# Norms by halves, a staggered attention and one float32r product in an eight-core graph kernel

**Trace summary.** How to read it: one execution, slowest core, us unless ns; L and a number is a source line. 1 busy time by engine, 2 the same in 40 slices (tenths; PEclk the granted TensorE clock), 3 DMA queues, 4 the chain that set the end, 5 groups by cost and what they waited for, 6 DMA issues and landing times.

```text
span 512.4 us, 6474 instructions; the slowest of 8 cores (511.2 to 512.4 us)
## 1 busy us (share of the span) xinstructions
PE 495.3 (97%) x2326; PEld 406.2 (79%) x2326; DVE 293.5 (57%) x784; ACT 219.6 (43%) x453; POOL 37.2 (7%) x70
## 2 busy tenths in 40 slices
PE   6999999999999999999999999999998999899995
PEld 4788999899899898998998978888873446676884
DVE  6868545454565454744555579666666355613575
ACT  5733222212262221523222434665559836146764
POOL 0000000000120000300002103000001010200004
PEclk9999999999999999999999999999999999999998
DMA  7402111101102011011000000022003000010001
GB/s 169 142 9 75 41 42 41 42 1 42 41 5 59 21 42 43 0 42 41 1 1 1 0 0 2 1 66 99 1 4 99 1 0 1 2 42 1 0 1 41
DMA packets 15343, 16.16 MB, mean 32 GB/s; under 512 B 1104, under 2 KB 10960, under 8 KB 15312
## 3 DMA queue, kind: packets, MB, share of 16 engines
q1 hardware_dynamic: 15312, 15.76, 10.9%
HBM read 14.70 MB, written 0.52 MB: 30 GB/s over the span
## 4 chain that ended last, share of the span: by engine, by line
PE 89%; DVE 4%; ACT 3%; POOL 1%; issue 1%; DMA 1%; POOLq 0%; SPq 0%; DVEq 0%
PE banks L1357 16%; PE banks L1356 16%; PE banks L1355 16%; PE banks L1487 6%; PE banks L1489 6%; PE banks L1488 6%; PE banks L1595 5%; PE banks L1727 5%; PE banks L1384 4%; ACT wide L748 2%; PE banks L1350 1%; DMA adj_rows<-in_adj 1%; PE banks L1635 1%; PE banks L1752 1%; POOL rstd L428 1%
## 5 line engine op out<-in xcount | busy, mean ns | idle before, releaser
L1357 PE MATMUL banks<-Eh,Vl 128*128 128x384 f32 x192 | 64.3, 335 | 0.0
L1355 PE MATMUL banks<-Eh,Vh 128*128 128x384 f32 x192 | 64.3, 335 | 0.0
L1356 PE MATMUL banks<-El,Vh 128*128 128x384 f32 x192 | 64.2, 335 | 0.0
L1357 PE MATMUL banks<-Mh,xl 128*128 128x512 f32 x128 | 50.1, 391 | 0.0
L1355 PE MATMUL banks<-Mh,xh 128*128 128x512 f32 x128 | 50.1, 391 | 0.0
L1356 PE MATMUL banks<-Ml,xh 128*128 128x512 f32 x128 | 50.0, 391 | 0.0
L957 DVE TENSOR_TENSOR S<-banks,Cb 128x256 f32<-128x256 f32 x64 | 27.1, 423 | 37.3 <-PE banks L1357 37.3
L482 ACT ACTIVATE S2h<-S 128x512 fp32r<-128x512 f32 (+1 forms) x19 | 10.7, 565 | 80.5 <-DVE xn L959 80.5
L544 ACT ACTIVATE xn<-xn,znm,zrs 128x128 f32<-128x128 f32 x64 | 26.4, 483 | 34.6 <-DVE znm L932 34.6
L482 ACT ACTIVATE Vh<-banks 128x512 fp32r<-128x512 f32 x32 | 19.1, 598 | 45.5 <-PE banks L1357 45.4
L767 DVE TENSOR_TENSOR Vl<-banks,Vh 128x512 fp32r<-128x512 f32 x32 | 22.1, 691 | 27.7 <-ACT Vh L482 27.7
(11 more groups left out here) (240 smaller groups left out, 1056.7 us busy)
## 6 DMA issues: line engine op xcount, KB each, us to landing
xs<-in_x SPq DMA_DIRECT2D x16, 256.0 KB, 3.2
xsT<-in_xT SPq DMA_DIRECT2D x16, 256.0 KB, 3.5
LW<-in_lw SPq DMA_DIRECT2D x4, 512.0 KB, 7.7
adj_rows<-in_adj SPq DMA_DIRECT2D x4, 256.0 KB, 5.2
adjT<-in_adjT SPq DMA_DIRECT2D x1, 1024.0 KB, 10.4
adjm<-in_adj SPq DMA_DIRECT2D x1, 1024.0 KB, 6.9
spare<-xn SPq DMA_DIRECT2D x16, 32.0 KB, 1.9
early<-in_later SPq DMA_DIRECT2D x1, 384.0 KB, 9.3
```

The lines of the kernel that those rows point to most:

```text
L1355: pe.matmul(dst, lh, rh, start=(k == 0), stop=False)
L1356: pe.matmul(dst, lh, rl, start=False, stop=False)
L1357: mm = pe.matmul(dst, ll, rh, start=False, stop=(k == len(pairs) - 1))
```

**Starting point.**

| what | us |
|---|---|
| median of 3 runs | 514.38 |
| the profiled execution's own time | 514.48 |
| its span, slowest core | 512.4 |
| TensorE busy | 495.3 (97%) |
| VectorE busy | 293.5 (57%) |
| ScalarE busy | 219.6 (43%) |
| GpSimd busy | 37.2 (7%) |

**Computes.**

```python
x = layernorm(x + L0(x, adj))    # 8 Euler steps with adj
x = layernorm(x + L1(x, adj))    # GCN, batch norm, relu, second product, batch norm
x = layernorm(x + L2(x, adj))    # causal attention with adj as additive mask
x = layernorm(x + L3(x, adj))    # two graph products, then LSTMs over windows of 1, 2, 3, 4 steps

# L1
agg = einsum('nm,bmd->bnd', A_hat, x).reshape(-1, 128)
h   = relu(batchnorm(agg @ W1.T + b1, g1, be1))     # mean and variance over all 16 x 512 rows
out = batchnorm(h @ W2.T + b2, g2, be2)
```

**Change tried.** The batch norms' statistics of sequences 0 to 6 and 7 to 12 are aggregated while the pipeline still runs; the last aggregation reads two such parts (count, mean, count times variance) and the three last sequences. The scale of the two hidden halves is computed one half after the other. Epsilon is added by VectorE instead of GpSimd, here and in the layer norms. The beta of the second batch norm is added by TensorE into the bank of the layer norm's input. Layer norms go by halves of two row blocks. Attention's steps of sequence 0 and 1 are interleaved. The high parts of the adjacency for L3 are copied after `outputs` instead of ahead of it, and three fillers ahead of `outputs` are gone. The first skip length's product becomes three float32r products. The diff, cut to its core:

```diff
+FOLDS = ((0, 7), (7, 13))
+LAST = 13
+LW_SPLIT = 4
...
-            pool.wait_ge(s["bn_ag"], 2)
-            pool.tensor_scalar(bve[:, 0:2], bmv[:, 0:2, 1], EPS, None, ALU.add).then_inc(s["bn_ve"], 1)
-            pool.wait_ge(s["bn_ve"], 1)
-            pool.tensor_tensor(brs[:, 0:2], bve[:, 0:2], mhalf[:, 0:2], ALU.pow).then_inc(s["bn_rs"], 1)
+            def power(out_v, ve_v, s_ve, n, s_rs):
+                pool.wait_ge(s_ve, n)
+                pool.tensor_tensor(out_v, ve_v, mhalf[:, 0:ve_v.shape[-1]], ALU.pow).then_inc(s_rs, 1)
+            def batch_norm_scale(c):
+                pool.wait_ge(s["bn_ve"], c + 1)
+                pool.tensor_tensor(brs[:, c:c + 1], bve[:, c:c + 1], mhalf[:, 0:1], ALU.pow)\
+                    .then_inc(s["bn_rs"], 1)
+            for h in range(HT):
+                batch_norm_scale(h)
...
-            for n, (var, out_v) in enumerate((
-                    (mv, rstd), (mv2, rstd2))):
+            batch_norm_scale(HT)
+            for n, out_v in enumerate((rstd, rstd2)):
                 for b in range(OWN):
-                    inv_sqrt(out_v[:, b, :], (ve, ve2)[n][:, b, :], var[:, b, :, 1], EPS, s["l_ag"],
-                             OWN * n + b + 1, s["l_ve"], s["l_rs"])
+                    for half in range(2):
+                        at_ = slice(2 * half, 2 * half + 2)
+                        power(out_v[:, b, at_], (ve, ve2)[n][:, b, at_], s["l_ve"], 2 * (OWN * n + b) + half + 1,
+                              s["l_rs"])
...
+                        if b == B - 1:
+                            act.wait_ge(s["n_st"], HT * b + h + 1)
+                        elif b == B - 2 and h:
                             act.wait_ge(s["n_st"], HT * b + 1)
                         act.activation(y1[:, h, bass.ds(b, 1), :].rearrange("p b n -> p (b n)"),
...
-            act.wait_ge(s["n_agg"], B)
-            for k in range(NT):
-                copy(Th[:, k, :], adjT[:, k, :], "t_cp")
-            act.wait_ge(s["bn_sc"], 2)
...
+                    if t == 0:
+                        act.wait_ge(s["bn_sc"], 2 * (h + 1))
...
+            turned_second(0)
+            queries(0)
+            values(0)
+            turned_second(1)
+            exponents(0, 0, 1)
+            queries(1)
+            exponents(0, 1, NT)
+            exponents(1, 0, NT)
+            act.wait_ge(s["a_pt"], 1)
+            copy(pT[:, 0, 2, 0:256], ps[:, 2, 0:256], "a_pts")
+            values(1)
+            act.wait_ge(s["a_pt"], 2)
+            copy(pT[:, 1, 0, :], ps[:, 4, :], "a_pts")
+            copy(pT[:, 1, 2, 0:256], ps[:, 6, 0:256], "a_pts")
+            act.wait_ge(s["ld_lstm"], 16 * SKIPS)
+            copy(LWh, LW[:, 0, 0, :], "w_split")
+            for b in range(OWN):
+                for k in range(NT):
+                    act.wait_ge(s["a_x3"], NT * b + k + 1)
+                    copy(x3h[:, b, k * P:(k + 1) * P], xn[:, k, b, :], "k_hi")
...
-                    for h in range(HT) if b < B - 1 else (1, 0):
-                        if b == B - 1 and h:
-                            dve.wait_ge(s["n_w1"], B)
+                    for h in range(HT) if b != B - 2 else (1, 0):
+                        if b == B - 1:
+                            dve.wait_ge(s["n_w1"], HT * b + h + 1)
+                        elif b == B - 2 and h:
+                            dve.wait_ge(s["n_w1"], HT * (b + 1))
                         else:
                             dve.wait_ge(s["n_y1"], HT * b + h + 1)
                         dve.nop(nofuse=True)
-                        dve.bn_stats(bst1[:, h, bass.ds(b, 1), :].rearrange("p b k -> p (b k)"),
-                                     ps[:, 2 + 2 * u + h, :]).then_inc(s["n_st"], 1)
-            def fold(a, z, gam, bet, n):
-                dve.wait_ge(s["bn_rs"], n)
-                dve.tensor_tensor(bsc[:, a:z], brs[:, a:z], gam, ALU.mult).then_inc(s["bn_sc"], 1)
-                dve.wait_ge(s["bn_sc"], 2 * n - 1)
-                dve.tensor_tensor(bms[:, a:z], bmv[:, a:z, 0], bsc[:, a:z], ALU.mult).then_inc(s["bn_ms"], 1)
-                dve.wait_ge(s["bn_ms"], n)
-                dve.tensor_tensor(bsh[:, a:z], bet, bms[:, a:z], ALU.subtract).then_inc(s["bn_sc"], 1)
+                        dve.bn_stats(statistics(h, b), ps[:, 2 + 2 * u + h, :]).then_inc(s["n_st"], 1)
+                        if b == B - 1:
+                            whole(h, HT * b + h + 1)
+                    for f, (_, z) in enumerate(FOLDS):
+                        if b == z - 1:
+                            partial(range(HT), f, HT * z)
+            def statistics(c, b):
+                if b >= LAST:
+                    return fin[:, c, 1 + b - LAST, :]
+                return bst1[:, c, b, :] if c < HT else bst2[:, b, :]
+            def partial(columns, f, n):
+                a, z = FOLDS[f]
+                before = (HT + 1) * f if columns[0] < HT else (HT + 1) * 2 + 2 * f
+                dve.wait_ge(s["n_st"], n)
+                for c in columns:
+                    raw = bst1[:, c, a:z, :] if c < HT else bst2[:, a:z, :]
+                    dve.bn_aggr(fin[:, c, 0, 3 * f + 1:3 * f + 3], raw.rearrange("p b k -> p (b k)"))\
+                       .then_inc(s["bn_pre"], 1)
+                dve.wait_ge(s["bn_pre"], before + len(columns))
+                sums = fin[:, columns[0]:columns[-1] + 1, 0, 3 * f + 2]
+                dve.tensor_scalar(sums, sums, float((z - a) * N), None, ALU.mult).then_inc(s["bn_pre"], 1)
+            def whole(c, n):
+                dve.wait_ge(s["n_st"], n)
+                dve.wait_ge(s["bn_pre"], (HT + 1) * 2 if c < HT else (HT + 1) * 2 + 4)
+                dve.wait_ge(s["c_const"], 3)
+                dve.bn_aggr(bmv[:, c, :], fin[:, c, :, :].rearrange("p b k -> p (b k)")).then_inc(s["bn_ag"], 1)
+                dve.wait_ge(s["bn_ag"], c + 1)
+                dve.tensor_scalar(bve[:, c:c + 1], bmv[:, c:c + 1, 1], EPS, None, ALU.add).then_inc(s["bn_ve"], 1)
+            def minus_mean(c, bias):
+                dve.wait_ge(s["bn_ag"], c + 1)
+                dve.scalar_tensor_tensor(bms[:, c:c + 1], bmv[:, c:c + 1, 0], -1.0, bias, ALU.mult, ALU.subtract)\
+                   .then_inc(s["bn_ms"], 1)
+            def fold(c, gam, bet):
+                dve.wait_ge(s["bn_rs"], c + 1)
+                dve.tensor_tensor(bsc[:, c:c + 1], brs[:, c:c + 1], gam, ALU.mult).then_inc(s["bn_sc"], 1)
+                dve.wait_ge(s["bn_ms"], c + 1)
+                dve.wait_ge(s["bn_sc"], 2 * c + 1)
+                dve.scalar_tensor_tensor(bsh[:, c:c + 1], bms[:, c:c + 1], bsc[:, c:c + 1], bet,
+                                         ALU.mult, ALU.add).then_inc(s["bn_sc"], 1)
...
             for h in range(HT):
-                dve.bn_aggr(bmv[:, h, :], bst1[:, h, :, :].rearrange("p b k -> p (b k)")).then_inc(s["bn_ag"], 1)
-            dve.wait_ge(s["bn_ag"], HT)
-            dve.tensor_tensor(bmv[:, 0:HT, 0], bmv[:, 0:HT, 0], b1c, ALU.add).then_inc(s["bn_ag"], 1)
-            dve.wait_ge(s["bn_ag"], HT + 1)
-            fold(0, 2, g1c, be1c, 1)
-            for k in range(NT):
-                dve.wait_ge(s["t_cp"], k + 1)
-                sub(Th[:, k, :], Tl[:, k, :], adjT[:, k, :], "t_lo")
+                minus_mean(h, b1c[:, h:h + 1])
+                fold(h, g1c[:, h:h + 1], be1c[:, h:h + 1])
...
-                dve.bn_stats(bst2[:, t, :], ps[:, 2 + u, :]).then_inc(s["n_st"], 1)
+                dve.bn_stats(statistics(HT, t), ps[:, 2 + u, :]).then_inc(s["n_st"], 1)
+                for f, (_, z) in enumerate(FOLDS):
+                    if t == z - 1:
+                        partial((HT,), f, HT * B + z)
             pipeline(outputs, B, 0)
-            dve.wait_ge(s["n_st"], (HT + 1) * B)
-            dve.bn_aggr(bmv[:, 2, :], bst2[:, :, :].rearrange("p b k -> p (b k)")).then_inc(s["bn_ag"], 1)
-            dve.wait_ge(s["bn_ag"], HT + 2)
-            dve.tensor_tensor(bmv[:, 2:3, 0], bmv[:, 2:3, 0], b2c, ALU.add).then_inc(s["bn_ag"], 1)
-            dve.wait_ge(s["bn_ag"], HT + 3)
-            fold(2, 3, g2c, be2c, 2)
+            whole(HT, (HT + 1) * B)
+            minus_mean(HT, b2c)
+            dve.wait_ge(s["bn_rs"], HT + 1)
+            dve.tensor_tensor(bsc[:, 2:3], brs[:, 2:3], g2c, ALU.mult).then_inc(s["bn_sc"], 1)
             batch_norms_done(dve)
-            for b in range(OWN):
-                dve.tensor_scalar(zs[:, b, :], y2[:, b, :], bsc[:, 2:3], bsh[:, 2:3], ALU.mult, ALU.add)\
-                   .then_inc(s["a_z"], 1)
-            for b in range(OWN):
-                dve.wait_ge(s["a_t1"], b + 1)
-                norm_stats(rows4(ps[:, 4 * b + 1, :]), stats[:, b], mv[:, b], s["l_st"], s["l_ag"], b + 1)
-            for b in range(OWN):
-                dve.wait_ge(s["l_rs"], b + 1)
-                normalise(rows4(x2s[:, b, :]), rows4(ps[:, 4 * b + 1, :]), mv[:, b], rstd[:, b], s["a_x2"])
+            dve.wait_ge(s["bn_ms"], HT + 1)
+            for b in range(OWN):
+                for half in range(2):
```

(184 more changed lines are left out.)

76 lines of the change are left out of this document (30 added, 46 removed).

**Estimate beforehand.** Behind 380 us of unbroken TensorE work, serial chains between dense TensorE stretches were taken to set the end. Gains of 2.3 + 2.0 + 1.6 + 0.6 + 0.3 = 6.8 us gave 507.6 us, between 504.6 and 511.6.

**Effect.** The edit saved 0.76% of the run time.

| | us |
|---|---|
| before, median of the runs | 514.48 |
| changed, median of 4 runs | 510.42 (510.31 to 510.92) |
| ratio, 95% interval | 0.9924 (0.9906 to 0.9941) |
| span of the profiled execution, slowest core | 507.7 (before 512.4) |

The change makes the kernel 4.06 us faster, 0.8%. The cores begin the GCN stage up to 1.3 us apart, so the traces are compared from the first product of that stage on, as medians of the eight cores (us after that product, and differences to the kernel before). The last two runs of the experiments fell on a chip on which the granted clock of four cores in the one and six in the other sank to 0.81 from about 428 us on; of them only the cores that stayed near full clock are read (four and two).

A forecast was written before the change was run, and what follows sets the result against it.

The forecast's parts named there:

- up to 380 us TensorE never stops, and none of that changes: Everything up to 380 us: TensorE runs without a stop and the change alters nothing there; no gain or loss counted.
- First norm: Last products' reading to first product after the norm, a 7.5 us chain: shorter aggregation, GpSimd step saved, 2.3 us off.
- Second norm and attention: Turning about 1 us forward, some 0.5 given back; sequence 0's queries about 3 us earlier; weighted values 2 us earlier.
- Third norm: Stretch after the weighted values: halved norms and block-wise copies shorten sequence 1's wait, another 1.6 us off.
- First skip length: Four float32 products, 3.45 us, become twelve float32r ones, 2.8; low parts hide behind the other sequence: 0.6 us off.
- Tail: End of the kernel: one GpSimd step less, 0.3 us off.
- The way to slower: Fillers removed, clock at half ahead of attention for about ten of 13.8 us: costs 10 us, 517 us; slower 0.07.

The follow-up runs named there:

- The last two runs of the experiments: Changed kernel with class norms' epsilon back on GpSimd, 518.0 us; changed kernel with the layer norm behind attention whole, 518.4 us; kernel before there 522.39.

**Why the prediction was right and where it was wrong.**

The prediction was 507.6 us, between 504.6 and 511.6; measured were 510.42. The direction, and shorter chains as the reason, were right; the gain of 6.8 us was 4.06, or 4.37 by the traces, aligned at the first GCN product. The 2.43 us that are missing there are 1.48 in the GCN stage, 0.79 in the second norm and attention and 0.38 in the later skip lengths, less 0.22 that the other terms gave above their forecast. The time lies in the range because the range was 7 us wide.

**The main cause of the gain** is that the serial chains between TensorE's dense stretches became shorter: by 2.29 us at the first norm, 1.21 at the second norm and attention, 1.64 at the third norm, 0.71 in the first skip length and 0.38 at the end. The piece whose loss costs most is the stagger of attention, by which sequence 0's products run while sequence 1 is still being normalised: with both sequences in step again and all else as changed, the kernel took 513.59 us, 3.2 more than with the stagger and only some 0.8 less than before. About 2.2 us of that are the wait of TensorE for sequence 1's norm. The rest goes with the clock: after that pause it fell to half on one core of the eight in the execution that was traced, which cost that core 1.6 us, and the slowest core sets the time. The kernel before, in the same order, kept its clock, with longer fillers in that gap.

**The step that failed: "up to 380 us TensorE never stops, and none of that changes."** TensorE never stops, but the products of the GCN stage became slower, 231 ns apart in the mean instead of 226.7, and the stage lost 1.48 us. Of these, 1.16 us come from nothing but the addresses: the new statistics tile moved most operands by 96 bytes, off a multiple of 64. With the old addresses the changed kernel took 509.40 us, and the kernel before with 96 unused bytes took 515.42 instead of 514.36 us. The other 0.32 us stay at the old addresses, at the stage's start, and are open.

**First norm, 2.3 us forecast, 2.29 measured.** The sum fits, and GpSimd is off the chain, but only one part was tried alone. With the last aggregation reading all sixteen sequences again the norm's chain was 1.03 us longer: 0.65 as two aggregations of 0.60 instead of 0.28 us stand in line ahead of the first scale, and 0.36 as VectorE paused ahead of them, for which the traces name no reason.

**Second norm and attention, 2.0 us forecast, 1.21 measured.** The second norm was put at 1 us forward less 0.5 given back; VectorE's output came 0.94 us earlier, but TensorE took it only 0.31 us earlier, since the beta products and fillers ran until then; the longer aggregation of sixteen sequences cost nothing there. The queries of sequence 0 started 2.3 us earlier than the outputs' end explains; 3 were forecast. Of that 1.1 us were given back up to the last weighted value, as TensorE turned sequence 1 in between (0.44 us) and waited 0.47 us for ScalarE's copy of its queries. The prediction called attention's TensorE work solid and said it would only shift; with the stagger it has gaps, and without it, though all norms were halved, its queries began only 0.3 us earlier than before.

**Third norm, 1.6 us forecast, 1.64 measured.** With this norm whole again and its copies in one piece, the graph product came 1.08 us later, so the halves are the larger part of it. Some 0.36 us of the rest are a pause of VectorE on the chain of the kernel before, gone with this norm whole too, which was not forecast; that the sum fits so well is in part luck.

**First skip length, 0.6 us forecast, 0.71 measured.** The low parts hid behind the other sequence as expected, but the path is another: in place of four float32 products of 3.45 us and one of ScalarE's gate functions, one gate's three float32r products and all four gate functions, 2.67 us, stand on the chain.

**Tail, 0.3 us forecast, 0.38 measured, and given back ahead of it.** The later skip lengths were priced at nothing and became 0.38 us longer. The epsilon that VectorE adds in the LSTM's class norms instead of GpSimd is not the reason: with that addition back on GpSimd 0.23 us returned, but as much returned with it on VectorE, both without the partial aggregates and with the third norm whole. All three lack a pause of 0.24 us between two of VectorE's aggregations in the last skip length. What puts it into the changed kernel is open.

**The way to slower**, a clock at half ahead of attention, did not come in the changed kernel: its clock stayed at 1.00 there. It was near: with attention in step and the change's shorter fillers it fell to half for 3.4 us on one core of the eight, and cost that core 1.6 us, not the 10 us that were feared.

**What to carry to other kernels.**

A tile that is added or shortened moves every tile behind it: compare the spacing of the products in stages that the change does not touch, and pad to the old addresses before anything is concluded. Of two like chains, start one early and let its products fill the wait for the other; here that also kept TensorE's clock where the fillers had been shortened. A shorter chain is worth nothing where the next engine has been given work for that time. When a run made to test one instruction gains or loses a few tenths of a microsecond, look in the trace whether the time lies at that instruction: here pauses of VectorE, which other versions of the kernel lacked for reasons that stay open, made up all or part of it.

**What the runs showed of the hardware.**

Where most float32r operands of the GCN products started 32 bytes past a multiple of 64, the settled steps of a product with 512 columns varied from 224 to 238 ns; with all at a multiple of 64 they were 226.3 to 226.9, on all eight cores, in the kernel before and in the changed one when its tiles were put back. The same tiles gave even steps of 226 or 227 ns at the stage's start in the changed kernel, and uneven ones of 224 to 236 in the kernel before. The float32r products of the Euler stage, of which all operands moved to 32 past a multiple of 64, kept their pace: on every core the 100th to the 1300th matmul record are as far apart in both traces, to 0.01 us. In the GCN stage the parts of W1 did not move; whether this makes the difference between the two stages is open.

VectorE paused at places that differ between versions of the kernel, waiting for nothing that the profile shows: 0.24 us between two aggregations in the LSTM of the changed kernel, 0.36 ahead of the first norm's aggregation without the partial aggregates, 0.36 in the third norm of the kernel before. The first two moved all that came behind them; the third lies on the chain of waits. Their cause is open.

With attention in step, a stretch of 2.00 us in which TensorE was busy for 0.56 to 0.81 us left the granted clock at 1.00 on seven cores, three of them at 0.56 or 0.57, and brought it to half (1.2 of 2.4 GHz) for 3.4 us on the eighth, at 0.68, in one execution. The Trainium skill's page "TensorE: Matmul & The Clock Gate" says in its Part 1, section "What's actually happening", that the throttled state is the default and activity releases it. The trace agrees: on that core the clock fell behind the pause and came back at 428 us with TensorE busy throughout.
